# A fused three-layer kernel: other places for the layer norms, the residual loads and the output matmuls

### What is the reference?

```python
x = x + 0.5 * ffn(layernorm(x)); x = x + attn(layernorm(x)); x = x + 0.5 * ffn(layernorm(x))
# x: (4, 4096, 1024) f32
def ffn(x):                      # hidden 4096
    h = bit_linear(x, w1)        # x by token to int8 steps of max|x|/127, w to -1, 0, 1
    h = depthwise_conv1d(h)      # three taps along the tokens, then + b
    return bit_linear(silu(h), w2)
def attn(x):                     # 16 heads of 64
    q, k, v = heads(x @ Wq), heads(x @ Wk), heads(x @ Wv)
    return heads_joined(softmax(q @ k.T + bias) @ v) @ Wo
```

### What was edited?

In the FFNs the layer norms of a group's four tiles begin at steps 0, 2, 20, 22 and not 0, 7, 14, 21; `xin` has two buffers and a tile is loaded two ahead; the small per-tile values have two places. The four token tiles of the down-projection run one step apart, so that each half's banks end in four steps following each other, with one L516 operation in each. `xres` has two buffers for four: unit u+2 is loaded once unit u is stored. In attention the sixteen output matmuls of a tile take four passes of four (t = 1, 5, 9, 13) and not two passes of eight, and the tile's later stages move back with them. Left out below: the same index change in further lines, and waits shifted in the same manner.

```diff
@@ -218,33 +218,34 @@
...
+        o_x = take(D)
         o_uq = take(ND * P // 2)
         o_m, o_e1, o_y = take(512), take(P), take(YR * 512)
-        o_yq, o_xr, o_s2 = take(NC * 256), take(4 * 512), take(512)
+        o_yq, o_xr, o_s2 = take(NC * 256), take(2 * 512), take(512)
         assert off[0] <= 32768
...
         s2bc = big[:, o_s2:o_s2 + 512]
-        xres = [big[:, o_xr + 512 * i:o_xr + 512 * (i + 1)] for i in range(4)]
+        xres = [big[:, o_xr + 512 * i:o_xr + 512 * (i + 1)] for i in range(2)]
         yq = big16[:, 2 * o_yq:2 * o_yq + NC * 512]
-        xin = ph.sb("xin", [128, D], F32)
+        xin = [big[:, o_x:o_x + D], ph.sb("xin", [128, D], F32)[:, :]]
         xfirst = T1.ap().bitcast(F32)
...
                 return xfirst[:, D * i:D * (i + 1)]
-            return xin[:, :]
+            return xin[i % 2]
...
         cv = [ph.sb(f"cv{i}", [128, 512], F32) for i in range(3)]
-        small = ph.sb("small", [128, 160], F32)
+        small = ph.sb("small", [128, 176], F32)
         sm, k0 = {}, 0
-        for k, n in [("bn6", 12), ("mv", 2), ("rs", 1), ("amx", 1), ("acol", 8), ("e1c", 8),
-                     ("rec", 1), ("fcol", 1), ("a2", 4), ("e2", 8), ("rec2", 4), ("s2", 4),
+        for k, n in [("bn6", 24), ("mv", 4), ("rs", 2), ("amx", 2), ("acol", 8), ("e1c", 8),
+                     ("rec", 2), ("fcol", 2), ("a2", 4), ("e2", 8), ("rec2", 4), ("s2", 4),
                      ("carry", 2 * NC), ("wacc", NC), ("wtot", 2), ("wm", 2)]:
@@ -261,10 +262,10 @@
...
-        xild = ph.sem("xild")
+        xild = ph.sems("xild", 2)
         xfd = ph.sems("xfd", 5) if startup else []
         base = 5 if startup else pre
-        xrl, xsv = ph.sems("xrl", 4), ph.sems("xsv", 4)
+        xrl, xsv = ph.sems("xrl", 2), ph.sems("xsv", 2)
         vs, bnd, rsd, xcd, amd = (ph.sem("vs"), ph.sem("bnd"), ph.sem("rsd"), ph.sem("xcd"),
...
@@ -308,8 +314,8 @@
...
             if g + 1 < NG:
-                for j in range(4):
-                    i, s = 4 * (g + 1) + j + 1, ct - 7 * j
+                for j, at in enumerate((0, 2, 20, 22)):
+                    i, s = 4 * (g + 1) + j + 1, ct - at
                     if 0 <= s < 9 and (i >= pre or s >= 7):
@@ -318,14 +324,16 @@
...
-        LASTN = NS + A + 34
+        LASTN = NS + A + 37
...
                 def load_x(i):
-                    if i > pre and not (startup and i < 5):
-                        sync.wait_ge(q16d.h, q16d.at(i - pre))
+                    if startup and i == 6:
+                        sync.wait_ge(ternd.h, ternd.at(NC + 1))
+                    if i >= base + 2:
+                        sync.wait_ge(q16d.h, q16d.at(i - pre - 1))
                     r = rows_of(i)
@@ -338,20 +346,20 @@
...
-                def load_res(g, h, k):
-                    m = 8 * g + 4 * h + k
-                    if m >= 4:
-                        sync.wait_ge(xsv[k].h, xsv[k].at(16 * (m // 4)))
+                def load_res(u):
+                    g, h, k = u // 8, u // 4 % 2, u % 4
+                    if u >= 2:
+                        sync.wait_ge(xsv[u % 2].h, xsv[u % 2].at(16 * (u // 2)))
                     t = 512 * g + 128 * k
-                    sync.dma_start(out=xres[k], in_=xsrc[t:t + 128, 512 * h:512 * (h + 1)]
-                                   ).then_inc(xrl[k].h, xrl[k].up(16))
-
-                def store_res(g, h):
-                    for k in range(4):
-                        t = 512 * g + 128 * k
-                        sync.wait_ge(xod.h, xod.at(8 * g + 4 * h + k + 1))
-                        sync.dma_start(out=xdst[t:t + 128, 512 * h:512 * (h + 1)],
-                                       in_=xres[k]).then_inc(xsv[k].h, xsv[k].up(16))
+                    sync.dma_start(out=xres[u % 2], in_=xsrc[t:t + 128, 512 * h:512 * (h + 1)]
+                                   ).then_inc(xrl[u % 2].h, xrl[u % 2].up(16))
+                def store_res(u):
+                    g, h, k = u // 8, u // 4 % 2, u % 4
+                    t = 512 * g + 128 * k
+                    sync.wait_ge(xod.h, xod.at(u + 1))
+                    sync.dma_start(out=xdst[t:t + 128, 512 * h:512 * (h + 1)],
+                                   in_=xres[u % 2]).then_inc(xsv[u % 2].h, xsv[u % 2].up(16))
@@ -372,23 +380,25 @@
...
                             load_u(g + 1)
-                        else:
+                        elif g + 1 == max(PG, 1):
                             load_x(4 * g + 5)
-                    for i, s in ln_at(n):
-                        if s == 6 and i >= pre and i < 4 * (g + 2):
-                            load_x(i + 1)
+                            load_x(4 * g + 6)
                     tg, o = tail(n)
-                    if o == 10 and 0 <= tg < NG:
-                        if startup and tg == 0:
+                    if o == 10 and tg == 0:
+                        if startup:
                             sync.wait_ge(ternd.h, ternd.at(2 * NC))
-                        for k in range(4):
-                            load_res(tg, 0, k)
-                    if o == A + 17 and 0 <= tg < NG:
-                        store_res(tg, 0)
-                        for k in range(4):
-                            load_res(tg, 1, k)
-                    if o == A + 1 and 0 <= tg - 1 < NG:
-                        store_res(tg - 1, 1)
+                        load_res(0)
+                        load_res(1)
+                    for xg, h, at in ((tg, 0, A + 17), (tg - 1, 1, A + 1)):
+                        if 0 <= o - at < 4 and 0 <= xg < NG:
+                            u = 8 * xg + 4 * h + o - at
+                            store_res(u)
+                            if u + 2 < 8 * NG:
+                                load_res(u + 2)
+                    for j, at in enumerate((11, 11, 28, 30)):
+                        i = 4 * (g + 1) + j + 1
+                        if ct == at and g + 1 < NG and i >= pre and i + 2 < NT:
+                            load_x(i + 2)
                 for s in xsv:
@@ -401,38 +411,39 @@
...
                         vector.wait_ge(landed(i).h,
-                                       landed(i).at(16 if i < base else 16 * (i - base + 1)))
+                                       landed(i).at(16 if i < base else
+                                                    16 * ((i - base) // 2 + 1)))
                         vwait()
                         for j in range(2):
-                            vector.bn_stats(sm["bn6"][:r, 6 * j:6 * j + 6],
+                            vector.bn_stats(lnt("bn6", i)[:r, 6 * j:6 * j + 6],
                                             xtile(i)[:r, 512 * j:512 * (j + 1)]
...
                         vwait()
-                        if i > pre:
-                            vector.wait_ge(xcd.h, xcd.at(i - pre))
-                            vector.wait_ge(rsd.h, rsd.at(i - pre))
-                        vector.bn_aggr(sm["mv"][:r], sm["bn6"][:r, :12]
+                        if i > pre + 1:
+                            vector.wait_ge(xcd.h, xcd.at(i - pre - 1))
+                            vector.wait_ge(rsd.h, rsd.at(i - pre - 1))
+                        vector.bn_aggr(lnt("mv", i)[:r], lnt("bn6", i)[:r, :12]
                                        ).then_inc(bnd.h, bnd.up())
...
                         vector.wait_ge(xcd.h, xcd.at(i - pre + 1))
...
@@ -507,16 +518,16 @@
...
                     for xg, h, at in ((tg, 0, A + 16), (tg - 1, 1, A)):
-                        if o == at and 0 <= xg < NG:
-                            vector.wait_ge(mm2d.h, mm2d.at(32 * xg + 16 * (h + 1)))
-                            for k in range(4):
-                                m = 8 * xg + 4 * h + k
-                                vector.wait_ge(xrl[k].h, xrl[k].at(16 * (m // 4 + 1)))
-                                c = 4 * (xg % 2) + k
-                                vector.scalar_tensor_tensor(
-                                    xres[k], psA[:, 512 * k:512 * (k + 1)],
-                                    sm["e2"][:, c:c + 1], xres[k], AL.mult, AL.add
-                                ).then_inc(xod.h, xod.up())
+                        if 0 <= o - at < 4 and 0 <= xg < NG:
+                            k = o - at
+                            u = 8 * xg + 4 * h + k
+                            vector.wait_ge(mm2d.h, mm2d.at(32 * xg + 16 * (h + 1) + k))
+                            vector.wait_ge(xrl[u % 2].h, xrl[u % 2].at(16 * (u // 2 + 1)))
+                            c = 4 * (xg % 2) + k
+                            vector.scalar_tensor_tensor(
+                                xres[u % 2], psA[:, 512 * k:512 * (k + 1)],
+                                sm["e2"][:, c:c + 1], xres[u % 2], AL.mult, AL.add
+                            ).then_inc(xod.h, xod.up())
                     if 0 <= n - 2 < NS:
@@ -643,11 +654,18 @@
...
-                def mm2_chunk(g, q):
-
-                    h, p = divmod(q, 16)
-                    for k in range(4):
+                def mm2_step(n):
```

(115 more changed lines are left out.)

### What does the profiler show before the change?

The page is one execution under the profiler, slowest core; times in us unless marked ns, Lnnn a source line. Parts: engine busy times, 40 slices in busy tenths (PEclk is TensorE's granted clock), DMA queues, the critical chain, the costliest instruction groups (busy, mean ns, idle before and its releaser), DMA issues. The chain is left out here.

```text
span 3199.8 us, 55797 instructions; the slowest of 8 cores (3190.7 to 3199.8 us)
## 1 busy us (share of the span) xinstructions
PE 2818.6 (88%) x14456; PEld 1331.4 (42%) x14456; DVE 2221.9 (69%) x3415; ACT 2307.9 (72%) x3131; POOL 783.2 (24%) x911
## 2 busy tenths in 40 slices
PE   0466999999997996799989999999999997899998
PEld 0143444344342442344434444444444444443443
DVE  7889999998997882232135556666665656999893
ACT  2898776766765661434579999999999994767672
POOL 1123443533533210000021111111111111454220
PEclk9989999999998998899999999999999998999999
DMA  7700112211211123633244433333333432001101
GB/s 243 213 21 27 47 40 68 53 41 40 64 50 40 27 54 96 207 102 97 66 111 132 124 100 99 92 102 97 102 93 94 105 91 77 28 34 42 59 27 66
DMA packets 135516, 261.45 MB, mean 82 GB/s; under 512 B 29096, under 2 KB 63016, under 8 KB 135210
## 3 DMA queue, kind: packets, MB, share of 16 engines
q1 hardware_dynamic: 134054, 257.66, 28.5%
q10 hardware_dynamic: 1156, 0.22, 0.0%
HBM read 202.65 MB, written 55.17 MB: 81 GB/s over the span
## 5 line engine op out<-in xcount | busy, mean ns | idle before, releaser
L1733 ACT ACTIVATE p3et<-p3sc 128x820 bf16<-128x820 f32 (+1 forms) x1056 | 817.8, 884 | 25.2 <-DVE p3sc L1580 16.6
L1639 PE MATMUL p3av<-p3et,p3vx 128*128 128x410 bf16 (+1 forms) x2560 | 654.9, 337 | 34.3 <-DVE p3avs L1469 33.9
L1625 PE MATMUL p3sc<-p3qd,p3kd 128*128 128x410 bf16 (+1 forms) x2560 | 651.4, 335 | 15.2 <-DMA p3qd<-qscr 10.5
L658 PE MATMUL f1psA<-T,f1big 128*128 128x512 fp8e4 x2048 | 489.4, 381 | 12.9 <-ACT f1big L869 9.8
L860 ACT ACTIVATE f1cv<-f1H,cbsb,cwsb 128x512 f32<-128x512 f32 x256 | 207.8, 812 | 240.7 <-DVE f1H L547 231.1
L1580 DVE TENSOR_TENSOR p3sc<-p3sc,p3strip 128x410 f32<-128x410 f32 (+17 forms) x432 | 201.9, 467 | 248.2 <-PE p3sc L1625 237.4
L935 POOL COPY f1small<-f1H 128x2 f32<-128x2 f32 x224 | 235.3, 1051 | 520.5 <-DVE f1H L547 418.4
L1765 POOL COPY p3vx<-V 128x2048 bf16<-128x2048 bf16 x80 | 151.6, 1896 | 792.9 <-PE p3av L1639 792.7
L1639 PEld LDWEIGHTS p3av<-p3et,p3vx 128*128 128x128 bf16 x2560 | 240.4, 97 | 250.1 <-issue 67.2
L1625 PEld LDWEIGHTS p3sc<-p3qd,p3kd 128*128 128x128 bf16 x2560 | 216.5, 97 | 280.0 <-issue 168.7
L658 PEld LDWEIGHTS f1psA<-T,f1big 128*128 128x128 f16 x2048 | 190.0, 97 | 266.6 <-issue 62.8
(11 more groups left out here) (200 smaller groups left out, 4176.0 us busy)
## 6 DMA issues: line engine op xcount, KB each, us to landing
p3kd<-kscr SPq DMA_DIRECT2D x160, 256.0 KB, 4.0
f1big<-w SPq DMA_DIRECT2D x64, 512.0 KB, 7.0
p3strip<-sscr SPq DMA_DIRECT2D x64, 359.0 KB, 4.5
f1big<-x SPq DMA_DIRECT2D x64, 256.0 KB, 4.7
x1s<-f1big SPq DMA_DIRECT2D x64, 256.0 KB, 4.6
p2in<-x1s SPq DMA_DIRECT2D x32, 512.0 KB, 4.6
f1xin<-x SPq DMA_DIRECT2D x27, 512.0 KB
kscr<-p2st SPq DMA_DIRECT2D x64, 128.0 KB, 2.7
```

Of the source, the lines that this page charges most:

```text
L658: ins = tensor.matmul(ps, yq[:, 512 * c + 128 * k:512 * c + 128 * (k + 1)], T2[:, 1024 * c + 512 * h:1024 * c + 512 * (h + 1)], start=Fals ...
L1625: ins = tensor.matmul(sc[n % 3][:, 512 * i:512 * i + qw], kd[s][:, c:c + 128], qd[s][i][:, 0:qw], start=True, stop=True)
L1639: ins = tensor.matmul(av[:, 0:qw], vx[b % 2][:, 128 * kt:128 * (kt + 1)], et[n % 4][:, QW * i:QW * i + qw], start=(t == 0 and i == 0), sto ...
L1733: scalar.activation(dst, src, AF.Exp).then_inc(expd.h, expd.up())
```

### What were the times without the change?

| | before |
|---|---|
| time, median of 3 runs (lowest to highest) | 3205.34 us (3200.69 to 3594.23) |
| profiled execution, its own time | 3201.57 us |
| its span, slowest core | 3199.8 us |
| busy PE, DVE, ACT, POOL | 88%, 69%, 72%, 24% |
| mean granted TensorE clock, slowest core | 0.973 |
| 480 to 960 us (first FFN, six stretches of 80 us): PE busy | 78.92, 73.81, 76.31, 76.83, 74.88, 77.54 us |
| the same: DVE busy | 73.04, 77.94, 73.28, 71.91, 79.11, 72.94 us |
| 960 to 1040 us: PE busy, DVE busy, granted clock | 59.45 us, 58.00 us, 0.85 |
| 2000 to 2500 us (attention): PE busy, ACT busy | 482.79 us, 488.85 us |
| transposes of the running maximum (L721, once a group), first FFN: first, second group's, last | 285.5, 409.49, 1179.0 us |
| 1600 to 2700 us, ACT (L1733) waited for DVE's bias adds L1580 | 16.6 us in 38 times |
| 480 to 1200 us, DVE (L547) waited for PE (L689) | 29.8 us in 38 times |
| one operation of a step: L526, L555; L547; L590; L596; the 8 matmuls of one line | 0.74; 0.68; 0.69; 1.22; 1.89 us |

### Did it help?

Faster: a run takes 0.82% less time than it did.

| | before | after |
|---|---|---|
| ratio of the times, after to before | | 0.9918, 95% interval 0.9891 to 0.9945 |
| median of the runs in one comparison (19 each), lowest | 3243.01 us, 3200.69 us | 3197.18 us, 3175.44 us |
| profiled execution, its own time | 3201.57 us | 3176.89 us |
| its span, slowest core | 3199.8 us | 3175.4 us |
| clock of the slowest core | 0.973 | 0.976 |

What follows compares the result with a forecast made beforehand. PE and DVE were taken to nearly bound a first-FFN group (124.6 us), ACT to be busy 488.85 of 500 us in attention. Terms -18 -2 -15 -3 -3 +8 -3 = -36 gave 3169 us, range 3138 to 3203.

Steps and rivals of the forecast that it cites:

- The round trip of the residual: Both FFNs: with two buffers store and load follow each other, up to 4.8 + 4.7 us against about 6; +8 us.
- The strongest way to the other side: Residual round trip takes its full 9.5 us, DVE stalls about 3 us in each of 22 halves: 66 against 44 gained, 3227 us.
- The last exits: End of the two FFNs: their last exits were to save 3 us in all.
- The stall on the short tile: First FFN, last x tile of 127 rows: loading two tiles ahead saves 18 us, plus 2 for matmuls at the lower clock.
- The layer norms' new place and the single exits together: FFN groups: norms leave steps where DVE is the limit, single exits help likewise; 2.5 us a group, 15 for six, 3 in second FFN.
- The prediction's limit: First FFN groups: DVE's total stays, so at most 3.6 us a group can come back.
- Attention: Attention stage: ACT is busy 488.85 of 500 us and its matmul waits are small, so 3 us gained.

### Why was the prediction wrong?

The direction was right and the sum was not: 3169 us was forecast, 36 us less than before, and the ratio puts the time at 3179, 26 us less. One term missed by 20 us and the others by at most 3. The main cause of the measured outcome is that the groups of the first FFN became 39.1 us shorter (some 22 of them a stall on one slow DMA, which vanished too when only that DMA was cut in two, and 15.4 the layer norms' new place), while the two FFNs' drains, the stretches after the last up matmuls, took back 24.4 us for want of residual buffers.

**The round trip of the residual was put at +8 us over both FFNs and measured +27.8. This is the step that failed.** With two buffers a residual is loaded only after an earlier result has been stored from the same buffer, and the exit (the DVE operation that takes a bank out and adds the residual) waits for that load. The prediction set landing times from bursts of four (4.8 and 4.7 us) against two steps of the loop (one step for each of a group's 32 channel tiles), about 6 us. The steps of the drains are shorter, as they hold only the down matmuls: two last 4.3 us, against 6.2 from exit to exit of one buffer. So the third and fourth exit of each four wait, by 3.82 and 3.22 us at the very end, where before all four ran in one go of 2.72 us. The drains of the two FFNs went from 86.9 to 97.1 us and from 76.5 to 90.7. With the last twelve residuals of each FFN loaded ahead through six buffers they took 84.0 and 76.0 us, no exit waited for a DMA in the second, and the kernel took 3152.7 us (0.9838 of before). That shows the round trip as the cause.

In the groups the same round trip cost nothing. Issued singly, store and load land in 2.0 and 2.7 us, and two steps of a group leave room for them: one buffer's stores were 9.6 us apart. DVE waited 1.1 us for these loads in the last group, which took 112.6 us in both kernels. So the mechanism was named, with the wrong length of step. The strongest way to the other side priced it at 3 us for each of 22 halves (a half is 512 of a group's output columns, with four exits) alike and at nothing for the last half of each FFN, which nothing overlaps. Waits of 1.8 us and more came in 6 of the 24 halves, the three of each drain with the last one in it.

**The last exits were put at -3 us**, and with the round trip out of the way the two drains were 3.4 us shorter than before, so this term was about right. The prediction priced it by itself and did not ask where the residuals of the last four exits would be.

**The stall on the short tile was put at -20 us and is worth 22**: with that load alone cut in two, the group that held the stall went from 148.4 to 126.4 us by the medians of the eight cores. The wait of 17.89 us was read rightly; the other 4 us were put at 2. Behind the stall eight matmuls took 3.30 us that take 1.90 otherwise, at a granted clock of 0.50 from 1014 to 1024 us.

**The layer norms' new place and the single exits together were put at -15 us in the first FFN and -3 in the second.** The norms alone are 15.4 and 2.7 us: with them back at steps 0, 7, 14 and 21 four groups of the first FFN took 506.2 us and not 494.4. The prediction let the single exits help likewise, and they did not: with bursts of four those groups took 506.4 us by the medians of the eight cores, with single exits and the norms in their old places 506.2. The prediction's limit, that at most 3.6 us a group could come back, was badly founded as well. It averaged six groups to 124.6 us, one of which had no norm to do any more; those that had one took 127.1 (508.4 / 4) on the slowest core. After, they take 123.6, so 3.5 us each came back, 3.0 by the medians.

**Attention was put at -3 us** and gained 5 to 6: with its old stage alone put back, the stretch from the first to the last exponential went from 1015.0 to 1020.0 us, and no core of either kernel comes within 4 us of a core of the other. Why it is shorter stays open.

So -20 for the stall, -18 for the two FFNs' groups, -3 for the last exits, +8 for the round trip and -3 for attention should have been about -22.0, -18.1, -3.4, +27.8 and -5.0. That is -21 us; the some 3 us between this sum and the 24.4 of the spans are not assigned by any run. They are of the size by which stretches differ from core to core: the groups of the first FFN took 893.5 us on before's slowest core and 891.9 by the median, and projections and attention became 7.8 us shorter, of which attention is 5 to 6. That the time came within 10 us of the forecast, with a term 20 us too small, is in part luck: the stall, attention and this remainder each gave 2 to 3 us more than was put down for them.

### What carries over to other kernels?

Count buffers against the shortest step in which they turn over, not the usual one. At the end of a pipelined loop one half of the work is gone, steps are shorter, and a store-then-load round trip that was hidden comes out, where other buffers may be idle and can be lent: here that gave 27.8 us of drain back and took the kernel from 0.992 to 0.984 of before. And look at a DMA's row count before moving its issue: a tile one row short of the round number moved at 25 GB/s, and cutting it into 112 and 15 rows gained 0.6%, where the whole rearrangement gained 0.8%.

### What did the runs show of the hardware that was not expected?

- 508 KB in 127 rows took some 21 us at 25 to 29 GB/s, with the 16 DMA engines busy 0.06 of the time on average, as one alone would make; 448 KB in 112 rows and 60 KB in 15 rows, issued together, had both landed in 4.2 us.
- A DMA of 256 KB landed in 2.0 us (store) and 2.7 us (load) when issued singly, in 4.8 and 4.7 us in bursts of four, all by medians.
- The waits in the last drain cost clock as well. In after, the last 110 down matmuls of the second half took 25.60 us, in the kernel with the residuals ahead 23.91 us; the granted clock was 0.89 in 3125 to 3140 us, behind PE's waits of 1.68 and 1.79 us, and 1.00 in the 25 us before these; with the residuals ahead it was 1.00 in 3125 to 3140 us.
